# Row maxima of two PSUM banks in one VectorE instruction, in the 16x8-head attentions

## The diff under test

One instruction takes the maxima of both quads of a step, 128x1024 over two neighbouring banks into eight columns, and raises the semaphore once. It waits until both quads' scores are there; the exponentials of either quad wait for that one instruction.

```diff
                 def row_max(*quads):
                     def fn(u, d, g):
-                        for q in quads:
-                            dve.wait_ge(s["scores"], 4 * u + q + 1)
-                            sc = R.bank[2 + q][:, :].rearrange("p (h t) -> p h t", h=HQ)
-                            V.tensor_reduce(neg_max[:, q, :], sc, AX.X, ALU.max, negate=True).then_inc(s["maxed"], 1)
+
+                        q = quads[0]
+                        dve.wait_ge(s["scores"], 4 * u + q + 2)
+                        sc = R.psum[:, 2 + q:4 + q, :].rearrange("p b (h t) -> p (b h) t", h=HQ)
+                        V.tensor_reduce(neg_max[:, q:q + 2, :].rearrange("p q h -> p (q h)"), sc, AX.X, ALU.max,
+                                        negate=True).then_inc(s["maxed"], 1)
                     return fn
...
                 def exp(*quads):
                     def fn(u, d, g):
                         for q in quads:
-                            act.wait_ge(s["maxed"], 4 * u + q + 1)
+                            act.wait_ge(s["maxed"], 2 * u + q // 2 + 1)
                             wait(act, s["ptr"], 4 * u - 4)
```

## What the kernel has to compute

```python
x = x + _L2_xattn_ref(_layernorm(x), ctx_1024, ...)   # and _L3_xattn_ref
...
scores = jnp.einsum('bhxe,bhye->bhxy', Q, K) * scale
attn = jax.nn.softmax(scores, axis=-1)
ctx = jnp.einsum('bhxy,bhye->bhxe', attn, V)
return ctx @ Wo + bo
```

## The kernel as it stood

| | |
|---|---|
| time, median of 3 runs | 1828.55 us (1826.11 to 1830.01) |
| the profiled execution's own time | 1827.09 us |
| its span in the profile | 1825.3 us |
| TensorE busy (matmuls) | 1554.4 us (85%) |
| VectorE busy | 1246.4 us (68%) |
| ScalarE busy | 1045.9 us (57%) |
| first and last start of the maxima at line 1147 | 900.8 and 1612.1 us |
| a stretch of the layer 2 attention, 960 to 1100 us | TensorE 132.89, VectorE 122.29, ScalarE 113.90 us busy |
| a stretch of the layer 3 attention, 1420 to 1580 us | TensorE 152.71, VectorE 142.76, ScalarE 135.43 us busy |

### One profiled run, no edit

One profiled execution on the slowest core, in us unless ns is written; L12 is line 12 of the kernel. 1 busy time (PEld: TensorE's weight loads), 2 busy tenths in 40 slices (PEclk: granted clock), 3 DMA queues, 4 the chain that ended last, 5 costly groups with the idle time before them and its releaser, 6 DMA issues. The chain is left out here.

```text
span 1825.3 us, 45398 instructions
## 1 busy us (share of the span) xinstructions
PE 1554.4 (85%) x14573; PEld 1241.9 (68%) x14573; DVE 1246.4 (68%) x3524; ACT 1045.9 (57%) x3517; POOL 822.8 (45%) x1390
## 2 busy tenths in 40 slices
PE   3884559999999995588399999799958999988999
PEld 1673438888888883477266666588855666656888
DVE  5787876666666654126488888766747888877554
ACT  2452126777777772355388887344438888853443
POOL 2676443434443442554466664333346666522220
PEclk8555559999999997799599999899978999999999
DMA  8441119996000001231000000000000000000000
GB/s 296 105 114 43 49 43 120 120 113 63 2 2 2 2 2 65 60 91 49 28 12 10 9 9 7 1 1 1 1 15 18 18 20 20 13 3 4 13 14 20
DMA packets 144795, 71.89 MB, mean 39 GB/s; under 512 B 62576, under 2 KB 135168, under 8 KB 144224
## 3 DMA queue, kind: packets, MB, share of 16 engines
q1 hardware_dynamic: 142112, 64.38, 19.2%
q0 software_dynamic: 2496, 5.13, 0.8%
HBM read 43.30 MB, written 26.18 MB: 38 GB/s over the span
## 5 line engine op out<-in xcount | busy, mean ns | idle before, releaser
L1376 ACT ACTIVATE a_prob<-psum,a_neg_max 128x128 f32<-128x128 f32 x1024 | 281.8, 422 | 34.5 <-DVE a_neg_max L1147 34.5
L979 ACT ACTIVATE a_prob<-psum,a_neg_max 128x128 f32<-128x128 f32 x512 | 180.8, 379 | 112.0 <-DVE a_neg_max L883 111.9
L1147 DVE TENSOR_REDUCE a_neg_max<-psum 128x4 f32<-128x512 f32 x256 | 164.0, 683 | 66.9 <-PE psum L1279 66.9
L1289 PE MATMUL psum<-ident,a_prob 128*128 128x128 f32 x1024 | 164.2, 284 | 23.6 <-DVE a_probT L1154 14.9
L943 POOL TENSOR_TENSOR a_prob<-a_prob,a_rden 128x512 f32<-128x512 f32 x128 | 131.0, 1036 | 88.5 <-DVE a_rden L924 88.5
L1289 PEld LDWEIGHTS psum<-ident,a_prob 128*128 128x128 f32 x1024 | 114.6, 144 | 60.1 <-ACT a_prob L1376 37.0
L2122 DVE TENSOR_TENSOR mlp_wact<-mlp_act,mlp_choice 128x512 f32<-128x512 f32 x128 | 88.6, 692 | 94.0 <-PE psum L1924 93.5
L192 POOL TENSOR_TENSOR a_ln_rstd<-a_ln_var,minus_half 128x1 f32<-128x1 f32 x96 | 53.9, 562 | 205.5 <-DVE a_ln_var L187 205.5
L1962 ACT ACTIVATE mlp_sil<-psum 128x512 f32<-128x512 f32 x128 | 76.6, 598 | 120.6 <-DVE mlp_act L2115 87.3
L883 DVE TENSOR_REDUCE a_neg_max<-psum 128x4 f32<-128x512 f32 x128 | 82.4, 686 | 85.9 <-PE psum L800 83.9
L1935 PE MATMUL psum<-g_down,mlp_wactT 128*128 128x128 f32 x1024 | 136.4, 277 | 1.2 <-DVE X L2128 0.4
(11 more groups left out here) (410 smaller groups left out, 4463.3 us busy)
## 6 DMA issues: line engine op xcount, KB each, us to landing
expert_rows<-a_zeros SPq DMA_DIRECT2D x16, 1088.0 KB, 17.0
m_mb<-running_max_rows SPq DMA_DIRECT2D x32, 256.0 KB, 3.5
f_w<-in_experts SPq DMA_DIRECT2D x64, 64.0 KB, 1.8
a_cv<-in_ctxT SPq DMA_DIRECT2D x64, 64.0 KB, 1.9
mlp_x_slot<-expert_rows SPq DMA_DIRECT2D x46, 64.5 KB, 1.9
mlp_w<-in_f_w1b SPq DMA_DIRECT2D x8, 258.0 KB, 5.3
X<-in_x SPq DMA_DIRECT2D x4, 512.0 KB, 5.5
ctxT<-in_ctxT SPq DMA_DIRECT2D x1, 2048.0 KB, 11.3
```

The costliest lines, as they stand in the source:

```text
L979: ins = nc.scalar.activation(prob[:, h, odd, i * P:(i + 1) * P], R.bank[2 + odd][:, i * P:(i + 1) * P], ACT.Exp, bias=neg_max[:, odd, i:i ...
L1147: V.tensor_reduce(neg_max[:, q, :], sc, AX.X, ALU.max, negate=True).then_inc(s["maxed"], 1)
L1289: mm = T.transpose(R.bank[TURN_BANK][:, i * P:(i + 1) * P], prob[:, d, q, i * P:(i + 1) * P], R.ident[:, :])
L1376: ins = nc.scalar.activation(prob[:, d, q, i * P:(i + 1) * P], R.bank[2 + q][:, i * P:(i + 1) * P], ACT.Exp, bias=neg_max[:, q, i:i + 1])
```

## Timing with the edit

The edit cost 1.3% of the run time.

The changed kernel took 1851.04 us (median of 4, 1850.67 to 1855.85) against 1828.33 us (median of 4, 1826.11 to 1830.01): a ratio of 1.0131, 95% interval 1.0111 to 1.0151, so about 23 us slower. The span of the profiled execution rose from 1825.3 to 1849.1 us.

What follows compares the result with a forecast made beforehand. The prediction took a ring through VectorE's maxima, ScalarE's exponentials and store, and TensorE's matmuls to order each batch. It summed 32 x 0.43 + 32 x 0.57 = 32 us of loss and forecast 1858 us, range 1843 to 1868.

Steps and rivals of the forecast that it cites:

- The length of the wide instruction: On VectorE in both attention stages: one maximum instruction over both banks takes 1.21 us, against 1.29 for two back to back.
- The hand-over from VectorE to ScalarE: First attention stage, from the end of the maxima to the start of the exponentials: the same 0.13 us as before.
- The saving on VectorE: VectorE's row maxima: about 0.08 us gained per pair of quads, 10 us of busy time over 128 pairs.
- Layer 2's loss: First attention stage: exponentials start 0.53 us later, so 0.4 to 0.5 us per batch is lost, summed as 32 x 0.43.
- 0.1 us of slack: First attention stage: of the 0.25 us between the store's end and the matmuls' start, about 0.1 is slack.
- Layer 3's loss: Second attention stage: no visible slack before the turned matmuls, so near 0.6 us per batch is lost, summed as 32 x 0.57.
- The sum: Both attention stages, 32 batches each: 32 x 0.43 + 32 x 0.57 = 32 us lost.
- The second pair: Maxima of quads 2 and 3: early enough not to matter, since ScalarE still has the first eight exponentials to do.
- The strongest way to the other side: TensorE's queue has enough slack behind the store: 64 x 0.08 us won, about 1823 us; faster by over 0.2% given 0.04.
- the ring: Each attention batch: scores, VectorE's maxima, ScalarE's exponentials and store, then TensorE's matmuls and the rest of its queue to the next scores.

## Review

### Why the prediction was right, and where its sizes were off

- **Main cause.** Both quads' maxima came out of one instruction, so ScalarE's first eight exponentials started 1.34 us behind the start of the maxima instead of 0.81 (layer 2's attention) and 1.26 instead of 0.73 (layer 3's). In layer 2 ScalarE already stood waiting for that result (0.59 us a batch before, 1.15 after); in layer 3 it came free just as the first maximum was ready (no idle time before, 0.51 us after). Behind the exponentials on its queue stood a store that TensorE needs before it may go on; TensorE now stood idle 0.67 and 0.57 us a batch for it, and a batch grew from 7.38 to 7.96 us and from 7.82 to 8.08. With two instructions kept and only the wait for both put in, the batches took 7.97 and 8.10 us and the kernel 1858.3 us: the hand-over alone makes the loss. That the kernel gets slower by more than 1% was forecast from exactly this.

- **The length of the wide instruction** was estimated at 1.21 us from one maximum of 0.68 and two of 1.29; it measured 1.22. The hand-over from VectorE to ScalarE, put at 0.13 us, was 0.12 in layer 2 (1.34 less 1.22). The saving on VectorE was put at 0.08 us a pair, 10 us in all, and was 63 ns, 8.0 us in all (164.0 to 156.0 us busy). None of it reached the end, as forecast.

- **Layer 2's loss was put at 0.43 us a batch and measured 0.58.** The forecast took off 0.1 us of slack between the end of the store and the projections (0.25 us there). There is none: after the change TensorE waits for that store, and the distance is 0.26 us (1058.95 + 0.33 to 1059.54). It is all hand-over, and that is 0.10 of the 0.15 us missing. Another 0.03 us fits the wide instruction's wait for the second quad's scores: from the start of the last pass of the scores to the maxima it was 0.43 us (1045.83 to 1046.26) and became 0.46. The other 0.02 us lies between the maxima and the projections, which grew by 0.55 us and not by 0.53.

- **Layer 3's loss was put near 0.57 us and measured 0.26; this is the step that failed.** The forecast saw no slack between the exponentials and the matmuls that the store releases, and took the whole delay as lost. That was right up to that point, but slack stood further down TensorE's queue: before, its turn of quad 0 waited for VectorE's copy of quad 3 and so started 0.51 us behind the matmul ahead of it, after only 0.22. In that stage VectorE's list, at work without a gap from the maxima to that copy, had set the batch, and ScalarE's path was 0.29 us short of it. Two numbers bear this out: with only quads 2 and 3 merged VectorE's second maxima took 1.22 us for 1.27, and the batch fell by the same 0.05, to 7.77 us; and in the stage's last batches, where VectorE's list is shorter, the change cost the whole 0.59 us (7.31 to 7.90). A delay on the second longest path costs only what exceeds the longest.

- **The sum** of the two losses was 32 us (the 1858 us given is 29.5 above the time before, a little under its own sum), and the two errors partly cancelled, which is luck: 32 x 0.58 + 32 x 0.26 = 27 us by the measured batches, 26.2 us by the lengths of the two stages, and 22.7 us between the medians (23.8 between the profiled spans, whose other parts differ by 2.4 us the other way). The time, 1851.04 us, lies in the range given, 1843 to 1868.

- **The second pair was free, as forecast.** With only quads 2 and 3 merged the ratio was 0.9998 (0.9983 to 1.0013); with only quads 0 and 1 merged the whole loss was there, 1.0131. The strongest way to the other side named, about 1823 us, needed slack behind the store in both stages; only one of them had any, and half of what was needed.

The Trainium skill says in "Perfetto Trace Analysis", section "Optimizing Scalar/DVE Operations", that grouping work into larger operations can help where the engine is saturated, and that where it isn't, but causes bubbles on other engines, "breaking up instructions may allow work to be completed sooner". This case's traces agree with the second half: VectorE had 0.71 us idle a batch ahead of layer 2's maxima, and the two instructions kept apart give their first result 0.53 us sooner than the grouped one. On the first half they show little: where VectorE's list set the batch, in layer 3, grouping the second pair took off 0.05 us a batch, and the whole time did not move (0.9998). The same section gives about 125 ns of fixed cost for a VectorE instruction on PSUM; by it the change would have freed an estimated 16 us on VectorE, and the trace shows 8.0.

### What to carry to other kernels

Before merging two instructions into one, look at who waits for the first result: the merged one hands over everything at the end, so a consumer that is free when the first result comes loses the length of the second half, here 0.53 us for 0.063 us saved. Where the consumer still has work when the result is ready, as with the second pair here, the merge costs nothing, and here it gained only 0.05 us a batch in the stage where VectorE's list set the pace, too little to show in the whole time. To price a delay, follow it all the way round the ring to the next start of the same step, since slack behind the first wait (0.29 us in one stage, none in the other) decides what is left of it; and where one gate is removed, look for the next one fed by the same late result, since moving the store ahead gave back only 4.7 us of 22.7.

### What the runs showed that was not expected

- A second bank in the same instruction saved 63 ns of VectorE's busy time (two maxima 2 x 0.641 us, one wide one 1.219 us), though the duration of a single one, 0.68 us, suggests more: back to back, the two already overlapped (1.29 us for both).
- TensorE's busy time in the stretch from 1000 to 1060 us fell from 56.97 to 52.29 us, and the granted clock stayed at 1.00 (2.4 GHz) in both, as it did from 1420 to 1600 us. None of the loss in these stretches is clock. At the start of layer 3's attention it was 0.71 on the mean before (1370 to 1390 us) and 0.50, then 0.82 after (1370 to 1390 and 1390 to 1420 us); what part of that stage's 9.5 us lies there was not separated.
- With only quads 2 and 3 merged, layer 3's batch was 0.05 us shorter and its stage still 2.1 us longer (1371.5 to 1612.7 us, 241.2 against 239.1). In the stretch from 1370 to 1390 us its granted clock was 0.50 (1.2 GHz) where it was 0.71 on the mean before, and by the starts of the scores its second and third batch took 9.23 and 8.70 us against 8.07 and 7.08. Two profiled executions can't tell whether that belongs to the kernel; it stays open.
